# Last attention layer: the turned tile crosses from TensorE to ScalarE to VectorE in operations of four, four and two blocks

**Trace summary.** The page is one execution under the profiler, slowest core; times in us unless marked ns, Lnnn a source line. Parts: engine busy times, 40 slices in busy tenths (PEclk is TensorE's granted clock), DMA queues, the critical chain, the costliest instruction groups (busy, mean ns, idle before and its releaser), DMA issues. The chain is left out here.

```text
span 1213.2 us, 16543 instructions
## 1 busy us (share of the span) xinstructions
PE 1097.9 (90%) x6096; PEld 711.8 (59%) x6096; DVE 920.6 (76%) x1675; ACT 717.6 (59%) x903; POOL 74.1 (6%) x126
## 2 busy tenths in 40 slices
PE   6999988978989958889999999969989999999996
PEld 5665644547765543334544444436558888888885
DVE  6999936127558796979898997865358998888995
ACT  3324756025557564068887777745147777777774
POOL 3000142000013000000000000000000000000000
PEclk9999889998999978979999999989999999999999
DMA  4000000030030001104111100000021101111002
GB/s 159 6 1 1 0 2 1 1 110 30 1 89 9 1 0 48 63 1 149 45 46 45 46 24 2 2 1 1 1 63 33 30 4 33 33 33 32 1 1 85
DMA packets 25412, 37.48 MB, mean 31 GB/s; under 512 B 12002, under 2 KB 13332, under 8 KB 25334
## 3 DMA queue, kind: packets, MB, share of 16 engines
q1 hardware_dynamic: 25334, 36.42, 10.1%
HBM read 26.03 MB, written 2.70 MB: 24 GB/s over the span
## 5 line engine op out<-in xcount | busy, mean ns | idle before, releaser
L63 PE MATMUL wide<-arena 128*128 128x512 f16 (+9 forms) x2172 | 432.8, 352 | 21.7 <-DVE arena L989 7.1
L63 PEld LDWEIGHTS wide<-arena 128*128 128x128 f16 (+4 forms) x2172 | 246.3, 121 | 180.9 <-issue 30.5
L1858 PE MATMUL wide<-arena 125*65 125x512 f32 (+1 forms) x480 | 184.1, 520 | 0.0
L1443 PE MATMUL wide<-ident,arena 125*125 125x125 f32 (+3 forms) x954 | 131.9, 285 | 23.3 <-DVE arena L1402 15.6
L786 ACT ACTIVATE arena<-arena,b 125x1250 f32<-125x1250 f32 x80 | 106.7, 1336 | 61.0 <-PE wide L1858 56.7
L1336 DVE TENSOR_TENSOR arena<-wide,arena 125x1250 f32<-125x1250 f32 x80 | 116.7, 1459 | 31.7 <-PE wide L1848 31.6
L1443 PEld LDWEIGHTS wide<-ident,arena 125*125 125x125 f32 (+3 forms) x954 | 115.7, 186 | 37.3 <-ACT arena L884 16.6
L869 ACT ACTIVATE arena<-wide 125x1000 f16<-125x1000 f32 x80 | 80.8, 1009 | 76.3 <-PE wide L1443 76.3
L1858 PEld LDWEIGHTS wide<-arena 125*65 125x65 f32 x480 | 63.7, 139 | 102.9 <-issue 96.4
L1402 DVE SCALAR_TENSOR_TENSOR arena<-wide,arena 125x1000 f16<-125x1000 f32 x80 | 95.9, 1199 | 28.8 <-ACT arena L869 28.8
L884 ACT ACTIVATE arena<-arena,neg_max,unit 125x1250 f32<-125x1250 f32 x80 | 114.4, 1430 | 5.3 <-DVE neg_max L1429 5.3
(11 more groups left out here) (271 smaller groups left out, 1261.7 us busy)
## 6 DMA issues: line engine op xcount, KB each, us to landing
arena<-rows_kept SPq DMA_DIRECT2D x16, 625.0 KB, 6.0
arena<-arena SPq DMA_DIRECT2D x48, 156.2 KB, 2.9
arena<-in_L_gnn_W SPq DMA_DIRECT2D x3, 1024.0 KB, 7.7
x_nm<-in_x SPq DMA_DIRECT2D x2, 1250.0 KB
out<-x_nm SPq DMA_DIRECT2D x1, 2187.5 KB
arena<-in_L_gnn_W_l SPq DMA_DIRECT2D x1, 1024.0 KB, 5.8
arena<-in_L_gnn_W_r SPq DMA_DIRECT2D x1, 1024.0 KB, 8.2
arena<-in_L_gnn_Wk SPq DMA_DIRECT2D x1, 1024.0 KB, 5.2
```

The lines of the kernel that those rows point to most:

```text
L63: mm = pe.matmul(ps[0:rows, lo:hi], lhsT, rhs[:, lo:hi], start=start, stop=stop, skip_group_check=True)
L1443: return pe.transpose(dst, src, ident[0:k, 0:k])
L1858: m = pe.matmul(psW[1][0:VA, lo:hi], v_gat[0:ROWS, t, h, :], ring[n % RINGS][0:ROWS, lo:hi], start=(t == 0), stop=(t == TILES - 1))
```

**Old kernel.**

| | before |
|---|---|
| time, median of 3 runs | 1216.69 us (1211.23 to 1216.8) |
| the profiled execution's own time | 1215.0 us |
| its span | 1213.2 us |
| PE (TensorE matmul) busy | 1097.9 us, 90% |
| DVE (VectorE) busy | 920.6 us, 76% |
| ACT (ScalarE) busy | 717.6 us, 59% |
| from 860 to 1200 us, the tiles of the last layer: PE, DVE, ACT busy in 340 us | 321.20, 284.66, 232.50 us |

**Reference program.**

```python
def _L3_gnn_ref(x, batch, ei, W):            # H = 8 heads, Fh = 64
    src, dest = (ei[0], ei[1])
    q, k, v = jnp.split(x @ W, [Fqk, 2 * Fqk], axis=-1)
    q = (q * scaling).reshape(n, H, Fh)
    k = k.reshape(n, H, Fh)
    v = v.reshape(n, H, Fhv)
    aw = jnp.einsum('ehf,ehf->eh', q[src], k[dest])
    m = jax.ops.segment_max(aw, src, num_segments=n)
    e = jnp.exp(aw - m[src])
    alpha = e / jax.ops.segment_sum(e, src, num_segments=n)[src]
    out = jax.ops.segment_sum(alpha[:, :, None] * v[dest], src, num_segments=n)
    return out.reshape(n, Fv)
...
h = jnp.maximum(_layernorm(x, axis=-1), 0.0)
x = x + _L3_gnn_ref(h, batch0, edge_index, L3_gnn_W)
```

**Change tried.** The eight blocks of the first two banks are no longer handed on as one. TensorE signals after four blocks and again after eight; ScalarE and VectorE each make two operations of 125x500 where they made one of 125x1000; each bank of the next tile waits for its own bank of this one. The operations on the third bank's two blocks stay. No arithmetic changes.

```diff
@@ ScalarE, upper(n)
-                    act.wait_ge(S["turned3a"], n + 1)
-                    if s == 0:
-                        after(act, "pv3_full", pair - 1)
-                    act.mul(dst[:, 0:8, :].rearrange("p (b c) i -> p b c i", b=2), turned_a, UP).then_inc(S["hi3a"], 1)
+                    for b in range(2):
+                        act.wait_ge(S["turned3a"], 2 * n + b + 1)
+                        if s == 0 and b == 0:
+                            after(act, "pv3_full", pair - 1)
+                        act.mul(dst[:, 4 * b:4 * b + 4, :], turned_a[:, b, :, :], UP).then_inc(S["hi3a"], 1)
@@ VectorE, lower(n)
-                    wide = lambda i: dst[:, 0:8, i, :].rearrange("p (b c) i -> p b c i", b=2)
-                    dve.wait_ge(S["hi3a"], n + 1)
-                    stt(wide(2 + s), turned_a, UP, wide(s), ALU.mult, ALU.subtract).then_inc(S["lo3a"], 1)
+                    for b in range(2):
+                        four = slice(4 * b, 4 * b + 4)
+                        dve.wait_ge(S["hi3a"], 2 * n + b + 1)
+                        stt(dst[:, four, 2 + s, :], turned_a[:, b, :, :], UP, dst[:, four, s, :], ALU.mult, ALU.subtract).then_inc(S["lo3a"], 1)
@@ TensorE, turn_tile(n)
-                    after(pe, "lo3a", n)
-                    for j in range(8):
-                        m = turn(block_at(psW[1], ROWS, j), row[0:ROWS, j * ROWS:(j + 1) * ROWS], ROWS)
-                    m.then_inc(S["turned3a"], 1)
+                    for b in range(2):
+                        after(pe, "lo3a", 2 * n - 1 + b if n else 0)
+                        for j in range(4 * b, 4 * b + 4):
+                            m = turn(block_at(psW[1], ROWS, j), row[0:ROWS, j * ROWS:(j + 1) * ROWS], ROWS)
+                        m.then_inc(S["turned3a"], 1)
```

**Outcome.** New time over old: 0.9856, so faster.

| | before | after |
|---|---|---|
| time, median of 4 runs each | 1216.12 us | 1198.02 us (1192.67 to 1200.12) |
| ratio after to before | | 0.9856, 95% interval 0.9832 to 0.9879 |
| span of the profiled execution | 1213.2 us | 1195.2 us |
| PE, DVE, ACT busy in the whole span | 1097.9, 920.6, 717.6 us | 1095.1, 923.9, 729.5 us |

The kernel is 1.4% faster, 17.5 us by the ratio. No engine has less to do: TensorE makes the same 6,096 matmuls (2.8 us less busy, by ends that are modelled), and VectorE and ScalarE are busy 3.3 and 11.9 us longer. The gain is waiting that has gone. It is not the clock: in the tiles of the last layer the granted clock is 1.00, the upper level of 2.4 GHz, in both executions.

What follows compares the result with a forecast made beforehand. The last layer was taken as bound by a hand-over round of about 3.5 us a tile; shortening it saves 0.7 us per four tiles, 14 us over twenty groups, less 1 to 2 us: 1204 us, range 1197 to 1212.

Steps and rivals of the forecast that it cites:

- The ring: Last layer: turn, high part, low part, next turn into same banks; about 3.5 us a tile, near 2 us after.
- the plain step: Last-layer tile without fold or adding: 3.52 us, loses TensorE's 0.30 us wait for the low part.
- The steps in which TensorE also folds a pair's result: Last-layer tiles with a fold: no wait of TensorE in them, so they keep 3.68 us.
- The adding step: Last-layer tile where VectorE adds four results: VectorE comes to it earlier, so 4.16 falls to about 3.7 us.
- The second fixed cost: Added by halving operations: at most 0.15 us of VectorE a tile, mostly overlapped, and about as much of ScalarE.
- The sum: Last layer: 0.7 us for four tiles, 14 us for twenty groups, less 1 to 2 us for added fixed costs.
- a way to a slower kernel: Waits only move before the second halves; VectorE pays some 4 us over 80 tiles: 1221 us, chance of slower 0.06.

**Why the prediction was right, and where its sum was too small.**

Forecast were 1204 us, in a range of 1197 to 1212; measured are 1198.02 us. The main cause of the measured outcome is that the turned tile no longer goes round as one piece of eight blocks. Four tiles take 14.30 instead of 15.04 us, and VectorE's waiting for high parts, from 850 us to the end, fell from 28.8 to 1.3 us. That it is the overlap, and not the smaller operations, shows in a run with the same halves in which each hand-over waited for both: 1223.57 us beside 1215.66 us for the kernel before, with 15.35 us for four tiles and 30.1 us of those waits. Halves overlapping on the way forward alone gave 1202.38 us and 14.46 us; the bank handed back early, alone, gave 1208.12 us and 14.73 us.

Point by point:

- The ring of turn, high part and low part holds the plain step, a tile without a fold or an adding: right. The step fell from 3.52 to 3.24 us, 0.28 us for the 0.30 forecast, and the transposes have no wait in it.
- The steps in which TensorE also folds a pair's result are TensorE's own and keep 3.68 us: right. They take 3.63 and 3.68 us, with no wait of TensorE in them; in the second one VectorE now runs without a wait as well.
- The adding step, every fourth, in which VectorE adds four finished results, falls from 4.16 to about 3.7 us because VectorE comes to it earlier: right, 3.75 us. VectorE sets this step, and TensorE waits 0.41 us for the row maximum at its end.
- The second fixed cost is at most 0.15 us of VectorE a tile, mostly overlapped: right. Two low parts of 125x500 back to back take 1.25 to 1.26 us where one of 125x1000 took 1.20.
- The sum is the step that was mis-sized. It took 0.7 us for each of twenty groups of four tiles, 14 us, and subtracted 1 to 2 us for the fixed costs, so 12 to 13 us; measured are 17.5 us by the ratio. Four tiles gained 0.74 us with the fixed costs already in them, so there was nothing to subtract. And the first and the last tiles were reckoned like the others, though some of TensorE's other work isn't there to hide the ring. That 1198.02 us still lies in the range, 1 us from its edge, is owed to the width of the range.

The traces show what the first and last tiles gave. From the first turn to the fourth, where no results are folded yet and the first are weighed only after the third turn, the kernel before takes 10.60 us and the kernel after 9.06 us. Weight loads of the transposes before, from 900 to 915 us:

```profile
906.52 1.17 PEld L1443 LDWEIGHTS wide<-ident,arena 125*125 125x125 f32 x10 [1.22 <-issue]
...
910.04 1.17 PEld L1443 LDWEIGHTS wide<-ident,arena 125*125 125x125 f32 x10 [0.95 <-issue]
```

And after, from 900 to 913 us:

```profile
902.12 1.17 PEld L1445 LDWEIGHTS wide<-ident,arena 125*125 125x125 f32 x10 [0.67 <-DVE arena L1390]
...
904.52 1.17 PEld L1445 LDWEIGHTS wide<-ident,arena 125*125 125x125 f32 x10
...
907.64 1.17 PEld L1445 LDWEIGHTS wide<-ident,arena 125*125 125x125 f32 x10
...
911.18 1.17 PEld L1445 LDWEIGHTS wide<-ident,arena 125*125 125x125 f32 x10
```

The ring alone kept the first turns 3.5 us apart before; after, they come 2.40 and 3.12 us apart. From the third-last turn to the last addition it is 15.23 us before and 13.01 us after. So the gain of 17.2 us between the first turn and the last addition is 13.4 us in the steady stretch, 1.5 at the start and 2.2 at the end. The five steps at the two ends gained 3.7 us, where the steady rate would have given about 0.9 (an estimate: five quarters of 0.74). The rest of the 18.0 us between the two spans, 0.8 us, lies outside the tiles: the first turn, ahead of which the change touches nothing, came 0.86 us sooner in the execution after. In the profiles of the five kernels, which are alike up to there, it comes anywhere between 902.1 and 905.9 us; the cause of that stays open.

The prediction also named a way to a slower kernel: that the waits would only move in front of the second halves. That did not happen: VectorE's waits for high parts are 1.3 us. New waits did appear at the scores (10.9 us of TensorE for the maximum, 10.5 us of VectorE for scores). In the 14.30 us of four tiles they are 0.41 us of TensorE and 0.34 us of VectorE, so the two engines' work is now nearly equal.

The Trainium skill, in its page Perfetto Trace Analysis, section Optimizing Scalar/DVE Operations, says that where ScalarE or VectorE aren't saturated but cause bubbles on other engines, "breaking up instructions may allow work to be completed sooner". The trace agrees, with the signals split too: TensorE's 15.6 us of waits for the low part went away, while the same halves with whole hand-overs took 1223.57 us. The same section puts a fixed data-access cost of about 125 ns of busy time on each VectorE instruction that reads PSUM. Here a second low part costs 0.05 to 0.06 us back to back, and the measurement decides.

**What to carry to other kernels.**

Where a single buffer goes round several engines, add up one round of the hand-overs and compare it with each engine's own work per tile: if the round is as long, handing on in pieces by PSUM bank can pay even when the engines get more work, as it did here. It is the finer signals that pay: halving the operations without them made this kernel 0.55% slower, finer signals on the way forward alone made it 1.1% faster, on the way back alone 0.6%, and both 1.4%. Count also the first and last tiles, where less other work hides the round.

**What was not expected of the hardware.**

- A second operation in a back-to-back pair adds much less than the fixed part of one alone. From 1199 ns for 1,000 columns and 409 for 250, half should take 672 ns, and 671 ns was measured; but a pair takes 1.25 to 1.26 us from first start to last end on VectorE, since the second begins before the first's record ends. On ScalarE two halves of 589 ns take 1.06 to 1.07 us where the second has no wait, for 1.01 in one piece.
- On a path that nothing hides, these small additions count each time that the path passes a pair. In the kernel with halves and whole hand-overs it passes five pairs in four tiles, at 0.06 to 0.07 us each: 0.31 us, 0.12 of it in the plain step, where 0.16 was expected in all.
- The new place to wait between the fourth and the fifth transpose cost TensorE nothing that shows in three of four tiles: ten weight loads of transposes take 1.17 us as before, and 1.25 us only in the adding step.
